# A graph kernel whose visit loop is cut into five stretches, with a part of the nodes finished at the end of each

### What does this kernel compute?

```python
def _gat_layer(h, src, dst, Ws, Wd, a_s, a_d, bias):
    xs = (h @ Ws).reshape(N, H, C)
    xd = (h @ Wd).reshape(N, H, C)
    e = sum(xs * a_s, -1)[src] + sum(xd * a_d, -1)[dst]
    e = leaky_relu(e, 0.2)
    ex = exp(e - segment_max(e, dst)[dst])
    alpha = ex / (segment_sum(ex, dst)[dst] + 1e-16)
    return segment_sum(xs[src] * alpha[:, :, None], dst).reshape(N, H * C) + bias

h = x
for i in range(3):
    h = _gat_layer(h, ...)
    if i < 2: h = relu(h)
x1 = layernorm(x + h)
msg = einsum('ni,rio->rno', x1, W)[rel, src] + bias_term[rel]
gate = sigmoid(sum(msg * gw[rel], -1) + gate_bias[rel, 0])
out = layernorm(x1 + relu(segment_sum(msg * gate[:, None], dst) + x1 @ loop_weight))
```

### What does the change do?

The visit loop of each of the four layers is cut into five stretches, which end where all edges of the first 6, 12, 18, 23 and 25 tiles have been visited (rounded up to whole bodies of eight; the ends are worked out on chip). At the end of each stretch but the last, and again after the last, the engines do a part for those tiles: in layers 1 and 2 features and next table rows (`table_part`), in layer 3 x1, gates and messages (`relation_part`), in layer 4 the result (`result_part`). Since layer l's gathers still read the old rows while new ones are stored, there are two tables in turn. The parts use two PSUM banks of their own; `diag` and `diag_t` leave the ring; the message buffers go from four to two. The table's and the messages' stores are issued by ScalarE in place of SyncE. The layer loops are written out. In the head `src` and `x` come first, the first table is made ahead of the visit list, and the gathers no longer wait for that list (`s_ready` goes; the visits wait for `s_ctl` in its place).

```diff
+PART_TILES = (6, 6, 6, 5, 2)
-GBUF = 4
+GBUF = 2
-        xtab = nc.dram_tensor("xtab", (NP, RW), F32).ap()
+        xtabs = [nc.dram_tensor(f"xtab{b}", (NP, RW), F32).ap() for b in range(2)]
...
+        ps_scores, ps_w, ps_sum, ps_part = ps[0:2], ps[2:4], ps[4:6], ps[6:8]
...
-            with pool.Fori(0, L) as l:
-                clear(l)
-                pool.wait_ge(s_ready, 1)
-                stand(pool, s_tab, (l + 1) * (16 * PARTS))
-                gather(xtab, idx_gat, RW, l)
-            clear(L)
+            pool.wait_ge(s_idx, 1)
+            for l in range(L):
+                pool.wait_ge(s_tab, 16 * PARTS * (l + 1))
+                gather(xtabs[l % 2], idx_gat, RW, l)
+            pool.wait_ge(s_idx, 2)
...
@@ ScalarE @@
+            def relation_part(m):
+                pick(L - 1, m)
+                root(0, m)
+                for n, t, k in groups_of(m):
+                    act.wait_ge(s_x1, n + 1)
+                    act.copy(h_fm[:, t * P:(t + k) * P], ps_part[n % 2][:, 0:k * P]).then_inc(s_x1u, 1)
+                act.wait_ge(s_gz, m + 1)
+                act.activation(ge[:, 0:PART_TILES[m], :], gz[:, 0:PART_TILES[m], :], ACT.Exp,
+                               scale=-1.0).then_inc(s_ge, 1)
+                act.wait_ge(s_gate, m + 1)
+                for t in range(T_AT[m], T_AT[m + 1]):
+                    act.wait_ge(s_mu, 2 * (t + 1))
+                    for r in range(R_DVE, NREL):
+                        rows = gmsg[:, t % GBUF, r * D:(r + 1) * D]
+                        last = act.activation(rows, rows, ACT.Copy, scale=gate[:, t - T_AT[m], r:r + 1])
+                    last.then_inc(s_gm, 1)
+                    act.wait_ge(s_gm, t + 1)
+                    act.wait_ge(s_gd, t + 1)
+                    act.dma_start(gtab[t * P * NREL:(t + 1) * P * NREL, :].rearrange("(p r) d -> p (r d)", r=NREL),
+                                  gmsg[:, t % GBUF, :]).then_inc(s_gt[t % GBUF], 16)
...
-                with dve.Fori(1, n_bodies - 1) as i:
-                    visits(Q, base + i * Q, codes(dve, ENG.DVE, i, -LAG_ADD, Q + LAG_ADD + 1), l)
+                for m in range(PARTS):
+                    with dve.Fori(ends[m - 1] if m else 1, ends[m] if m < PARTS - 1 else n_bodies - 1) as i:
+                        visits(Q, base + i * Q, codes(dve, ENG.DVE, i, -LAG_ADD, Q + LAG_ADD + 1), l)
+                    if m < PARTS - 1:
+                        part(l, m)
...
@@ VectorE @@
+            def table_part(l, m):
+                if m >= 1:
+                    for n, _, _ in groups_of(m - 1):
+                        take_targets((l + 1) * 2 * PARTS + n, ps_part[n % 2])
+                features(l, m)
```

More of the change, by code:

```diff
@@ L209, in build @@
         block = ctx.enter_context(nc.Block())
-        edge_lists = (dst, src, et)
-        full_rows = E // GE - GR
-        tail = E - (GR + full_rows) * GE
+        MADE = "the codes are made on chip from slot, group and window numbers"
         def stand(eng, s, value):
@@ L236, in codes @@
             _, got = nc.values_load_multi_w_load_instructions(
-                row, engines=[kind], min_val=0,
-                max_val=(RING << 15) - 1, skip_runtime_bounds_check_because="made on chip from slot, group and window")
-            return got
-        def table_tiles():
-            return [(ps_table[(2 * m + k) % 4], m * TP + k * T0, (T0, TP - T0)[k]) for m in range(PARTS) for k in range(2)]
-        MADE = "the codes are made on chip from slot, group and window numbers"
+                row, engines=[kind], min_val=0, max_val=(RING << 15) - 1, skip_runtime_bounds_check_because=MADE)
+            return got
         def slot_of(eng, code):
@@ L262, in _ @@
[L262 to L270, removed]
@@ L296, in follow @@
                     free(g)
[L298 to L317, removed]
+            for l in range(L + 1):
+                follow(n_visits * l, l)
         @block.gpsimd
@@ new lines, in rows_out @@
+            def rows_out(n, bank, to):
+                t, m = GROUPS[n % (2 * PARTS)]
+                if n >= 2 * PARTS:
+                    act.wait_ge(s_tab, 16 * PARTS * (n // (2 * PARTS)))
+                act.wait_ge(s_t, n + 1)
+                rows = bank[:, 0:m * (D + H)].rearrange("p (t c) -> p t c", t=m)
+                act.copy(stage[:, t:t + m, 0:D], rows[:, :, 0:D])
+                act.activation(stage[:, t:t + m, D + 1:RW], rows[:, :, D:D + H], ACT.Copy,
+                               scale=SHRINK).then_inc(s_tu, 1)
+                if n % 2 == 1:
+                    tiles = slice(T_AT[to], T_AT[to + 1])
+                    act.wait_ge(s_tu, n + 1)
+                    act.dma_start(xtabs[n // (2 * PARTS) % 2][tiles.start * P:tiles.stop * P, :]
+                                  .rearrange("(t p) c -> p t c", p=P), stage[:, tiles, :]).then_inc(s_tab, 16)
@@ L371, in _, with pick @@
             act.dma_start(gateb_bc[:], gate_b.rearrange("r k -> (r k)").partition_broadcast(P)).then_inc(s_w, 16)
             act.dma_start(loop_sb[:], loop_w).then_inc(s_w, 16)
[L373 removed]
+            ends, n_bodies, n_visits, tail = counts(act)
             for s, n in ((s_p, LAG), (s_pc, LAG_SUM)):
                 act.sem_inc(s, n)
[L377 to L384 removed]
+            def pick(l, m):
+                w = slice(W_AT[m], W_AT[m + 1])
+                act.wait_ge(s_done, l * PARTS + m + 1)
+                for h in range(H // 2, H):
+                    rows = slice(h * W, (h + 1) * W)
+                    last = act.copy(diag[rows, 0:(w.stop - w.start) * C].rearrange("p (w c) -> p w c", c=C),
+                                    acc_w[rows, w, h * C:(h + 1) * C])
+                last.then_inc(s_pick, 1)
@@ L417, in visits, with root @@
                     expo(t, k)
-            with act.Fori(0, L) as l:
-                for n, (bank, t, m) in enumerate(table_tiles()):
-                    act.wait_ge(s_t, l * (2 * PARTS) + n + 1)
-                    rows = bank[:, 0:m * (D + H)].rearrange("p (t c) -> p t c", t=m)
-                    act.copy(stage[:, t:t + m, 0:D], rows[:, :, 0:D])
-                    act.activation(stage[:, t:t + m, D + 1:RW], rows[:, :, D:D + H], ACT.Copy,
-                                   scale=SHRINK).then_inc(s_tu, 1)
+            def root(first, m):
+                part = rstd[:, T_AT[m]:T_AT[m + 1]]
+                act.wait_ge(s_var, PARTS * first + m + 1)
+                act.sqrt(part, part).then_inc(s_root, 1)
@@ L426, in _ @@
+            for l in range(L):
+                part = table_part if l < L - 1 else lambda _, m: relation_part(m)
+                base = n_visits * l
                 stand(act, s_adu, (l + 1) * (2 * PARTS))
-                base = l * n_visits
                 code = codes(act, ENG.Activation, 0, 0, Q + 1)
@@ new lines, in turn_rows @@
+            def turn_rows(k):
+                pe.wait_ge(s_rows[k], 1)
+                for r, g in ((0, G0), (1, G1)):
+                    o = bank()
+                    for j in range(J):
+                        last = pe.transpose(o[:, j * g:(j + 1) * g], rows_f[k][0:g, r, j * P:(j + 1) * P], ident[0:g, 0:g])
+                    last.then_inc(s_set, 1)
+            turn_rows(1)
+            for n in range((NT + 3) // 4):
+                if n % 3 == 0 and n < 6:
+                    pe.wait_ge(s_xin[n // 3], 16 * (n // 3 + 1))
+                if n >= 4:
+                    pe.wait_ge(s_xtf, n - 3)
+                for t in range(4 * n, min(4 * n + 4, NT)):
+                    last = pe.transpose(ps[n % 4][:, (t - 4 * n) * P:(t - 4 * n + 1) * P], x_nm[:, t, :], ident[:])
+                last.then_inc(s_xt, 1)
@@ new lines, in table_rows, with targets @@
+            def table_rows(n, bank):
+                t, m = GROUPS[n % (2 * PARTS)]
+                w = w_gat[:, n // (2 * PARTS), :]
+                for k in range(m):
+                    last = pe.matmul(bank[:, k * (D + H):(k + 1) * (D + H)], lhsT=h_fm[:, (t + k) * P:(t + k + 1) * P],
+                                     rhs=w, start=True, stop=True)
+                last.then_inc(s_t, 1)
+            def targets(n, bank):
+                t, m = GROUPS[n % (2 * PARTS)]
+                pe.matmul(bank[:, 0:m * P], lhsT=adx_now[:].rearrange("p h w -> p (h w)"),
+                          rhs=h_fm[:, t * P:(t + m) * P], start=True, stop=True).then_inc(s_ad, 1)
@@ L491, in _ @@
+            pe.wait_ge(s_wfold, 1)
+            pe.wait_ge(s_xtf, (NT + 3) // 4)
+            for n in range(2 * PARTS):
+                if n >= 4:
+                    pe.wait_ge(s_tu, n - 3)
+                table_rows(n, ps[n % 4])
+            turn_rows(0)
+            turn_rows(2)
             pe.wait_ge(s_lc, 1)
             o = bank()
-            for k in range(4):
-                last = pe.matmul(o[:, k * GR:(k + 1) * GR], lhsT=lo_cnt_x[:, k, :], rhs=ident[0:GR, 0:GR],
-                                 start=True, stop=True)
```

(197 more changed lines are left out.)

633 lines of the change are left out of this document (243 added, 390 removed).

### Where does the old version spend its time?

How to read it: one execution, slowest core, us unless ns; L and a number is a source line. 1 busy time by engine, 2 the same in 40 slices (tenths; PEclk the granted TensorE clock), 3 DMA queues, 4 the chain that set the end, 5 groups by cost and what they waited for, 6 DMA issues and landing times.

```text
span 4346.9 us, 83085 instructions
## 1 busy us (share of the span) xinstructions
PE 2681.3 (62%) x17143; PEld 2330.3 (54%) x17144; DVE 2482.7 (57%) x7327; ACT 1889.5 (43%) x3830; POOL 3049.3 (70%) x3164
## 2 busy tenths in 40 slices
PE   3666666666566666666666666666646555555555
PEld 2565565555455655555555555555533444444544
DVE  5666666666666666666666666666675222222324
ACT  1665565565465655565545566556534000000000
POOL 3777777776577777777567777777723777777774
PEclk7999899998799999899879999999977555565556
DMA  2222222222122222222122222222203122222111
GB/s 76 55 54 55 54 54 54 54 54 48 46 54 55 54 54 54 53 54 53 38 56 55 54 54 55 54 53 54 54 14 145 53 53 53 53 53 53 53 52 45
DMA packets 121639, 237.50 MB, mean 55 GB/s; under 512 B 51618, under 2 KB 66575, under 8 KB 121560
## 3 DMA queue, kind: packets, MB, share of 16 engines
q0 software_dynamic: 100352, 211.74, 20.9%
q1 hardware_dynamic: 18104, 22.62, 1.5%
q10 hardware_dynamic: 3104, 2.43, 0.2%
HBM read 216.77 MB, written 19.81 MB: 54 GB/s over the span
## 4 chain that ended last, share of the span: by engine, by line
POOL 64%; issue 23%; DMA 5%; DVE 3%; SPq 1%; PE 1%; DVEq 1%; ACT 1%; POOLq 0%; ACTq 0%
POOL ring L345 64%; DMA ring<-xtab,idx_gat 3%; DMA ring<-gtab,idx_rel 1%; DVE h_fm L937 1%; SPq L283 1%; ACT ring L461 1%; PE bank L552 0%; DMA ring<-in_edge_type_dram 0%; POOLq L216 0%; DVEq L894 0%; PE bank L526 0%; SPq L269 0%; DMA xtab<-stage 0%; DVE ring L879 0%; PE bank L599 0%
## 5 line engine op out<-in xcount | busy, mean ns | idle before, releaser
L345 POOL DMA_INDIRECT ring<-xtab,idx_gat x2352 | 2256.5, 959 | 774.4 <-issue 689.8
L514 PE MATMUL bank<-ident,lmask 128*128 128x128 f32 x3552 | 632.8, 305 | 952.8 <-DVE lmask L806 878.9
L526 PE MATMUL bank<-ring,pe_w 128*128 x7104 | 1068.5, 298 | 72.2 <-ACT pe_w L403 68.6
L391 ACT ACTIVATE relu<-bank,ad 128x512 f32<-128x512 f32 x888 | 611.2, 688 | 1009.5 <-PE bank L514 996.4
L526 PEld LDWEIGHTS bank<-ring,pe_w 128*128 128x128 f32 x7104 | 957.1, 209 | 143.0 <-issue 140.4
L514 PEld LDWEIGHTS bank<-ident,lmask 128*128 128x128 f32 x3552 | 421.2, 152 | 1135.4 <-DVE lmask L806 1050.9
L345 POOL DMA_INDIRECT ring<-gtab,idx_rel x784 | 742.3, 947 | 329.2 <-issue 220.5
L526 PE MATMUL bank<-ring,lmask 128*128 x2368 | 532.1, 407 | 467.6 <-DVE lmask L1019 467.6
L526 PEld LDWEIGHTS bank<-ring,lmask 128*128 128x128 f32 x2368 | 478.8, 306 | 521.6 <-issue 521.4
L806 DVE TENSOR_TENSOR lmask<-ring,dist 128x512 f32<-128x512 f32 x888 | 615.2, 693 | 202.6 <-issue 202.6
L846 DVE CUSTOM_DVE_ANT_0 nz<-bank,relu,nmax_old 128x512 f32<-128x512 f32 x888 | 661.2, 745 | 5.1 <-ACT relu L391 4.9
(11 more groups left out here) (125 smaller groups left out, 863.8 us busy)
## 6 DMA issues: line engine op xcount, KB each, us to landing
ring<-xtab,idx_gat POOLq DMA_INDIRECT x2352
gtab<-ring SPq DMA_DIRECT2D x25, 512.0 KB, 2.6
ring<-gtab,idx_rel POOLq DMA_INDIRECT x784
xtab<-stage SPq DMA_DIRECT2D x15, 332.5 KB, 3.5
out_dram<-x_nm SPq DMA_DIRECT2D x4, 384.0 KB
wr_sb<-in_L_gnn_W_dram ACTq DMA_DIRECT2D x1, 512.0 KB, 13.9
relb_bc<-in_L_gnn_bias_term_dram ACTq DMA_DIRECT2D x1, 512.0 KB, 14.8
gw_bc<-n_L_gnn_gate_weight_dram ACTq DMA_DIRECT2D x1, 512.0 KB, 12.2
```

The lines of the kernel that those rows point to most:

```text
L345: pool.indirect_dma_start(ring[:, g % RING, j, 0:width], None, table, bass.IndirectOffsetOnAxis(idx[:, g * J + j:g * J + j + 1], 0)).then_ ...
L391: act.activation(relu4[:, b, :], ps_scores[b][:], ACT.Relu, bias=ad4[:, bass.ds(window_of(act, code), 1)], scale=4.0).then_inc(s_relu, 1)
L514: last = pe.transpose(ps_scores[b][:, j * P:(j + 1) * P], lmask[:, b, j, :], ident[:])
L526: last = pe.matmul(ps_sum[b][:, 0:width], lhsT=weights[:, b, j, :], rhs=ring_flat[:, bass.ds(slot * (J * RW) + j * RW, width)], start=(j = ...
```

### How fast was the old version?

| | |
|---|---|
| time, median of 3 | 4348.55 us (4346.89 to 4348.62) |
| profiled execution | 4348.78 us, its span 4346.9 us |
| GpSimd busy | 3049.3 us (70%) |
| TensorE matmul busy | 2681.3 us (62%) |
| VectorE busy | 2482.7 us (57%) |
| ScalarE busy | 1889.5 us (43%) |
| granted TensorE clock, mean | 0.826 |

### What was expected?

GpSimd's gathers were taken to bound the kernel, with savings only in the holes between them: 4348 - 48 (table holes) - 40 (relation hole) - 24 (end) - 20 (head) = about 4216 us, range 4145 to 4290.

### Faster or slower?

Faster: a run takes 3.2% less time than it did.

The changed kernel takes 4212.23 us (median of 4 runs, 4209.38 to 4215.8) against 4348.59 us: ratio 0.9684, 95% interval 0.9673 to 0.9696. The profiled execution spans 4207.4 us, 139.5 less than the one before.

What follows compares the result with a forecast made beforehand.

Steps and rivals of the forecast that it cites:

- The gathers bound the kernel: Whole kernel: GpSimd's 3,136 gathers set the time, about 3,950 us; the other 400 us are five holes.
- case for a slower kernel: Visit loop: parts stop the engines until the ring fills and gathers stop inside layers; about 4400 us, chance of slower 0.05.
- The two table holes: Ends of layers 1 and 2, some 61 us each: shrink to about 37 us, saving 24, twice.
- The relation hole: End of layer 3, 141 us: five parts, about 210 us against 145 of room, leave about 100; saves 40.
- The end: After the last gathers, 49 us: shrinks to 25 us, saving 24.
- The head: Before the first gather, 82.7 us: table no longer waits for the visit list, 63 us; saves 20.
- The gathers left alone: Gathers of all layers: the change leaves their about 3,950 us as they are.

### Why was the prediction right in its total and off in three of its terms?

**Main cause.** The gathers of GpSimd set the pace in layers 1, 2 and 4, and in layer 3 up to its first part. The change cut the holes in which they stood still (the head, the three layer ends and the end) from 396.4 to 219.1 us, 177.3 less; the gathers themselves became 37.8 us slower, and the difference is the 139.5 us between the two spans. That the parts inside the visit loop are the reason, and not the loops being written out, the runs show: with the table parts of layers 1 and 2 put back behind the last visit the kernel took 4280.7 us in place of 4212.2, with the relation parts put back 4303.6, with the result parts put back 4266.0, and with the first gathers held until the visit list is made 4235.3. These four losses make 237 us, more than the 136 that the change gained, since parts done one after the other at the end cost more than the old layer ends (79.7 us against 62.2 after layer 1). What ScalarE's issuing of the stores and the two message buffers do by themselves, no run shows.

**The gathers bound the kernel: right.** The forecast was 4216 us, the time 4212.2. The forecast's case for a slower kernel, parts that hold up the visits until the ring is full and the gathers stop inside the layers, did not come about: inside the layers no gather waited longer than 1.1 us. One sum in it was loose and did no harm: 3,136 gathers at 1.25 us are 3,920 us, where it said 3,950, which is what the four stretches had measured together.

**The two table holes: right in the sum, a part mis-sized.** The parts were to fit into VectorE's waits for rows inside the layers, and the hole was to shrink to the drain (the visits behind the last gather), a part of two tiles and its store: 24 us saved twice. It was 21.9 and 24.0. A part of six tiles was put at 20 us; VectorE's visits stopped for 10.8 to 12.9 us from one score operation to the next, of which a visit at full pace is 2.6. What is left of the hole after layer 1 is mainly the drain and the last two tiles. The chain after, at that end (start us, us, what):

```profile
1069.44 1.17 PE bank L559 x8
1070.74 0.35 DVE acc L848
...
1076.33 1.26 PE bank L510 x4
...
1078.04 2.18 DMA xtab<-stage
...
1081.03 0.94 POOL ring L316
```

The last gather began at 1040.77 us, the last visit's sum was added at 1071.1, and from there the part of two tiles needs 10 us to the next gather.

**The relation hole: right mechanism, mis-sized.** Five parts of about 210 us against 145 us of room were to leave a hole of 100 (the 35 us above the difference have no name in the forecast); it is 83.5, and 57.2 us are saved in place of 40. The stops measured 43.0, 42.3, 42.1 and 39.3 us, or 156 us beyond the four visits, and the last part took about 28 us from the last score operation to the next gather: some 184 us. Behind the first stop the visits never caught up: VectorE waited for rows up to that stop (window 2131 to 2394 us) as in the other layers (second stretch of layer 2, 1370 to 1604), and from then to the layer's end not at all (what waited for what: us in total, times, longest):

```profile
DVE dist L833 <- SPq L277: 31.8, 21, 2.4
...
DVE dist L833 <- SPq L277: 19.1, 12, 2.2
```

Up to the next stop the visits took 2.89, 2.88 and 2.90 us each on average, against 3.27 to 3.30 in the same stretches of layer 2, where they wait for rows. The chain after goes through all four of these parts, in layer 1 through the fourth alone and in layer 2 through none; here the first, at 2410 us:

```profile
2410.06 2.73 PE bank L603 x12
2412.79 6.41 PE bank L612 x8
...
2421.84 2.81 DMA gtab<-gmsg
...
2427.89 2.76 DMA gtab<-gmsg
```

With one scaling of the messages left in place of six, the four stops lost 8.7 us and the hole lost 9.8, so in this layer visits and parts together, and not the gathers, set the end.

**The end: right.** 24 us were to be saved, 27.2 were.

**The head: the term that was too small.** The forecast was 63 us for the first gather, 20 saved; it started at 35.7, 47.0 saved. Before, the chain waited for the edge types, which landed at 46.6 us, and had all lists turned ahead of the table; after, it waits for the target list `dst` alone, which lands at 14.5 us, and then runs over the weights and the table. The kernel before, then the one after (chain; start us, us, what):

```profile
29.90 16.68 DMA ring<-in_edge_type_dram
...
65.10 1.39 DVE idx_rel L748 x2
...
66.85 8.08 PE bank L552 x46
...
75.88 5.78 DMA xtab<-stage
```

```profile
5.67 8.87 DMA acc<-in_dst_dram
14.56 0.69 DVE relu L676
...
19.73 1.63 PE bank L510 x12
...
27.28 7.56 DMA xtab<-stage
...
35.73 1.10 POOL ring L316
```

The forecast took off only the wait for the visit list; it missed that the table's matmuls would no longer stand behind the edge types' landing and the turning of the three edge lists, and that the lists landed sooner: SyncE, which had issued `x` between them, issued its last list at 29.9 us before and at 8.4 after. With the gathers held for the visit list alone they started at 63.9 us, which is the forecast's 63, and the kernel took 4235.3.

**The gathers left alone: wrong.** The forecast had the 3,950 us of gathers unchanged. They took 37.8 us more, because more of them now start while VectorE writes the score mask, as it catches up at full pace behind a part or a late start. In layers 1 to 3 the gathers over 1.0 us went from 191 to 379, of which 182 and 337 start inside the mask. Where the parts were moved out of the loop the stretch went back, in layer 3 from 1000.9 to 989.6 us and in layer 2 from 998.4 to 990.3; in layer 1 only from 1005.0 to 1001.4. There the visits start 45 us behind the gathers and catch up in any case; with the first gathers held until 63.9 us that stretch fell to 999.8. One such gather in the timeline after (start us, us, engine, line):

```profile
148.86 0.69 DVE L839 TENSOR_TENSOR lmask<-ring,dist 128x512 f32<-128x512 f32 x1 [0.23 <-issue]
...
149.33 1.04 POOL L316 DMA_INDIRECT ring<-xtab,idx_gat  x1 [0.30 <-issue]
...
149.47 0.75 DVE L872 CUSTOM_DVE_ANT_0 nz<-bank,relu,nmax_old 128x512 f32<-128x512 f32 x1
```

It starts while VectorE writes the score mask and ends at 150.37 us, 0.82 us behind the mask's end at 149.55. That distance is the same for nearly all of them: every one of the 336 gathers that start 0.05 to 0.50 us into the mask takes over 1.0 us, and they end 0.81 to 0.83 us behind its end, also where VectorE does nothing for 4 us after it:

```profile
1088.21 0.69 DVE L839 TENSOR_TENSOR lmask<-ring,dist 128x512 f32<-128x512 f32 x1 [0.23 <-issue]
...
1088.51 1.21 POOL L316 DMA_INDIRECT ring<-xtab,idx_gat  x1 [0.30 <-issue]
```

So it is the mask that holds them, and not the operation behind it. Replacing the mask by a shorter operation with one input took 41.3 us off the three stretches, and the kernel took 4154.7 us.

The Trainium skill, SBUF — State Buffer, section Who interferes with whom, says that a VectorE instruction with two SBUF inputs contends with a GpSimd instruction that reads SBUF. A gather reads its indices there. Here the trace agrees for the mask, which has two SBUF inputs: 337 of the 401 gathers that start in it take over 1.0 us, as the 1.04 us above, and of the 450 that start in the score operation, which reads one input from PSUM, none does. But two inputs are not needed: in the operation with one input that was put in the mask's place, 75 of 124 took over 1.0 us as well.

So the total was near by luck in part, because three misses cancel: against the forecast the head gave 27 us more, the relation hole 17 more, and the gathers took 38 back.

### What carries over to other kernels?

When one engine sets the pace, list its idle stretches and its busy ones separately: work moved beside it shortens the first, but can lengthen the second, here by 37.8 us against 177.3. Work inserted into a loop is free only up to the loop's slack: the table parts fitted, the relation parts did not, and what they took beyond the slack came back at the layer's end. The order of the head deserves the same reading of the chain as the loop: 47 us of the 177 came from it.

### What did the runs show of the hardware?

An indirect gather of 128 rows takes GpSimd 0.94 us and 0.30 us to the next, whatever the row's width here (133 or 128 numbers). Each of the 379 longer ones of layers 1 to 3 started inside a VectorE operation, 337 of them inside the score mask (693 ns, two inputs from SBUF). All 336 that started 0.05 to 0.50 us into that mask were held: they took 1.01 to 1.45 us and ended 0.81 to 0.83 us behind the mask's end, whatever VectorE did next. Gathers that started in the mask's first 0.03 us or its last 0.12 us took 0.94 to 0.95. The same holds for the mask of layer 4 (22 of 22 that started 0.05 to 0.50 us into it), where the score operation doesn't exist.

Length alone does not do it: none of the 450 gathers that started in the score operation (745 ns, one of its inputs from PSUM) was held. Nor are two SBUF inputs needed: the operation with one (475 ns) held 75 of 124, and these too ended 0.81 to 0.83 us behind its end. Why that one holds gathers and the score operation doesn't, no run shows.

At full pace the commonest time from one score operation to the next is 2.59 or 2.60 us, where two gathers with their gaps take 2.49. A hold of 0.10 us in every second gather makes the two equal, 0.94 and 1.04 and twice 0.30, and 230 gathers of layers 1 to 3 started 0.45 to 0.50 us into the mask, where the hold has that size; before the change 84 did. That the two engines fall into step in this way is an estimate from these numbers.
